# The first node phase of a graph network: two rounds of seven blocks taken side by side

**Trace summary.** The page is one execution under the profiler, slowest core; times in us unless marked ns, Lnnn a source line. Parts: engine busy times, 40 slices in busy tenths (PEclk is TensorE's granted clock), DMA queues, the critical chain, the costliest instruction groups (busy, mean ns, idle before and its releaser), DMA issues. The chain is left out here.

```text
span 13511.5 us, 200613 instructions
## 1 busy us (share of the span) xinstructions
PE 9181.0 (68%) x51550; PEld 7306.8 (54%) x51550; DVE 8151.6 (60%) x20601; ACT 6043.8 (45%) x14838; POOL 6369.4 (47%) x5659
## 2 busy tenths in 40 slices
PE   2366666666666676666727766767777777777766
PEld 1245555554555455555516665556666666666656
DVE  3255555555565666555677765556666666666654
ACT  0155555555555555555510002235555555555542
POOL 0055555555555565555518870024444444444430
PEclk7588888888888888888858886678888888888888
DMA  1122222222222222222325550024444444444443
GB/s 36 51 75 75 79 76 75 78 78 75 79 78 78 80 80 79 79 77 79 80 88 174 174 157 29 28 80 127 128 128 129 130 129 129 128 128 128 128 118 108
DMA packets 1025156, 1301.84 MB, mean 96 GB/s; under 512 B 356442, under 2 KB 662016, under 8 KB 1024516
## 3 DMA queue, kind: packets, MB, share of 16 engines
q1 hardware_dynamic: 773636, 838.93, 19.5%
q0 software_dynamic: 251136, 459.61, 13.6%
HBM read 830.83 MB, written 467.10 MB: 96 GB/s over the span
## 5 line engine op out<-in xcount | busy, mean ns | idle before, releaser
L1593 POOL DMA_INDIRECT conv_src<-conv_table,conv_pair x1872 | 1960.9, 1047 | 2168.3 <-DVE conv_prod L1756 1635.1
L573 POOL DMA_INDIRECT att_srcg<-src_table,att_rec x1680 | 1745.4, 1039 | 2102.1 <-DMA att_rec<-in_att_rec 945.6
L1684 ACT ACTIVATE conv_scaled<-conv_onehot,conv_pair 128x128 f32<-128x128 f32 x5592 | 1659.2, 387 | 1616.2 <-issue 652.2
L573 POOL DMA_INDIRECT att_dstg<-dst_table,att_rec x1680 | 1752.9, 1043 | 560.9 <-issue 557.5
L632 PE MATMUL att_banks<-att_ident,att_ch 128*128 128x128 f32 (+1 forms) x5004 | 788.1, 294 | 1702.5 <-ACT att_chT L721 1365.7
L632 PEld LDWEIGHTS att_banks<-att_ident,att_ch 128*128 128x128 f32 (+1 forms) x5004 | 588.2, 145 | 1938.7 <-ACT att_chT L721 1452.7
L1766 DVE SCALAR_TENSOR_TENSOR conv_acc<-conv_acc,conv_keep,conv_banks 128x320 f32<-128x320 f32 x1856 | 902.7, 507 | 831.1 <-PE conv_banks L1648 651.8
L1626 PE MATMUL conv_banks<-conv_w_last,conv_hid 64*128 64x224 f32 x1858 | 680.8, 451 | 925.9 <-DVE conv_prod L1756 900.2
L839 DVE TENSOR_TENSOR att_ch<-att_wS,att_m 128x512 f32<-128x512 f32 x418 | 288.9, 691 | 1537.9 <-ACT att_wS L713 1217.3
L1639 PE MATMUL conv_banks<-conv_prod,conv_onehot 128*128 128x192 f32 x3712 | 1131.7, 390 | 0.0
L645 PE MATMUL att_banks<-att_w_b,att_chT 128*128 128x224 f32 x3328 | 1068.0, 405 | 0.3
(11 more groups left out here) (339 smaller groups left out, 23049.4 us busy)
## 6 DMA issues: line engine op xcount, KB each, us to landing
agg<-conv_acc SPq DMA_DIRECT2D x928, 288.0 KB, 2.1
attend_msg<-messages SPq DMA_DIRECT2D x520, 320.0 KB, 3.0
messages<-att_msg SPq DMA_DIRECT2D x416, 320.0 KB
conv_pair<-in_conv_rec SPq DMA_DIRECT2D x944, 70.0 KB
att_es<-in_att_es SPq DMA_DIRECT2D x212, 256.0 KB
conv_src<-conv_table,conv_pair POOLq DMA_INDIRECT x1872
out_row<-agg SPq DMA_DIRECT2D x14, 2016.0 KB, 10.0
att_srcg<-src_table,att_rec POOLq DMA_INDIRECT x1680
```

The source lines that it names most:

```text
L573: g.indirect_dma_start(out=rows[slot][:, u, :], out_offset=None, in_=table[:, :], in_offset=bass.IndirectOffsetOnAxis(ap=rec[q][:, UNIT * ...
L1593: g.indirect_dma_start(out=src[q][:, u, 0, :], out_offset=None, in_=x_table[:, :], in_offset=bass.IndirectOffsetOnAxis(ap=ends[q][:, u // ...
L1684: last = s.activation(scaled[h][:, u, d, :], onehot[h][:, u, :], ACT.Copy, scale=geo[q][:, u // 2, u % 2, PLANE_AT[d]:PLANE_AT[d] + 1])
```

**Starting point.**

- median of 3 runs: 13552.98 us
- profiled execution, its own time: 13513.26 us
- its span in the profile: 13511.5 us
- 108 to 610 us: TensorE busy: 201.70 us of 502
- 108 to 610 us: VectorE busy: 112.30 us
- 108 to 610 us: ScalarE busy: 66.19 us
- 108 to 610 us: mean granted clock: 0.58

**Task.**

```python
s, v = _eq_ln(node_input, ln1_w0, ln1_b0, ln1_w1)
src_s = s @ msrc_ws
src_v = jnp.einsum('nud,uk->nkd', v, msrc_wv)
dst_s = s @ mdst_ws + mdst_bs
dst_v = jnp.einsum('nud,uk->nkd', v, mdst_wv)
...
# edges: messages, softmax by destination, sums; second layer; final norms
```

**Patch.** The 14 rounds become 7 turns of two rounds each, called halves 0 and 1. Each half has its own buffers, semaphores and four of the eight PSUM banks; a half's transposes and maps use the same four banks in turn. Since seven maps don't fit four banks, they run as a part of four blocks (LOW) and one of three (HIGH), the second after both keeps of the first. Keeping is one instruction for a whole part in place of one a block. Each engine takes a step of half 0, then the same step of half 1. VectorE forms the next turn's sums, and ScalarE its roots, between the LOW and the HIGH part; the next rows are loaded as soon as the norm has been applied; stores are waited for one turn later. The last turn stands outside the loop. The first two loads are requested ahead of the weights.

```diff
-                with sp.Fori(0, NODE_ITERS) as i:
-                    sp.dma_start(xb[:, :, :], xr[i]).then_inc(x_ready, 16)
-                    hold(sp, sp_passed, (dst_kept, i + 1))
-                    sp.dma_start(dr[i], out2[:, :, :]).then_inc(stored, 16)
-                    hold(sp, sp_passed, (src_kept, i + 1))
-                    sp.dma_start(tr[i], out[:, :, :]).then_inc(stored, 16)
-                    hold(sp, sp_passed, (stored, 32 * i + 32))
+                def load(i, h):
+                    hold(sp, sp_passed, (sem[h]["normed"], i + 1))
+                    sp.dma_start(xb[h][:, :, :], xr[2 * i + 2 + h]).then_inc(sem[h]["x_ready"], 16)
+                def store(i, h):
+                    hold(sp, sp_passed, (sem[h]["dst_kept"], i + 2))
+                    sp.dma_start(dr[2 * i + h], dst[h][:, :, :]).then_inc(sem[h]["dst_stored"], 16)
+                    hold(sp, sp_passed, (sem[h]["src_kept"], i + 2))
+                    sp.dma_start(tr[2 * i + h], src[h][:, :, :]).then_inc(sem[h]["src_stored"], 16)
+                with sp.Fori(0, TURNS - 1) as i:
+                    for h in range(2):
+                        load(i, h)
+                    for h in range(2):
+                        store(i, h)
...
             @block.vector
+                def keep(i, h, r, mapped, kept):
+                    n = r.stop - r.start
+                    wait(dve, h, mapped, i)
+                    p = banks[:, 4 * h:4 * h + n, :]
+                    v.tensor_tensor(dst[h][:, r, 0:S], p[:, :, S:2 * S], bc(bias[:, :], 1, n), ALU.add)
+                    v.tensor_copy(dst[h][:, r, S:FEAT], p[:, :, 2 * S + VD:2 * FEAT]).then_inc(sem[h][kept], 1)
+                def body(i, more):
+                    for h in range(2):
+                        norm(i, h)
+                    for h in range(2):
+                        dve.wait_ge(sem[h]["dst_stored"], 16 * (i + 1))
+                        keep(i, h, LOW, "mapped_low", "dst_low")
+                    if more:
+                        for h in range(2):
+                            sums(i + 1, h)
+                    for h in range(2):
+                        keep(i, h, HIGH, "mapped_high", "dst_kept")
...
             @block.scalar
+                def body(i, more):
+                    for h in range(2):
+                        turned_out(i, h)
+                    for h in range(2):
+                        keep(i, h, LOW, low_ready, "src_low")
+                    if more:
+                        for h in range(2):
+                            root(i + 1, h)
+                    for h in range(2):
+                        keep(i, h, HIGH, high_ready, "src_kept")
...
             @block.tensor
+                with pe.Fori(0, TURNS) as i:
+                    for h in range(2):
+                        turn(i, h)            # waits dst_kept, src_kept of the turn before, and normed
+                    for h in range(2):
+                        wait(pe, h, "turned_sb", i)
+                        maps(i, h, LOW, "mapped_low")
+                    for h in range(2):
+                        hold(pe, pe_passed, (sem[h]["dst_low"], i + 1))
+                        wait(pe, h, "src_low", i)
+                        maps(i, h, HIGH, "mapped_high")
```

More of the change, by code:

```diff
@@ L311, in phase_nodes_in @@
 def phase_nodes_in(nc, x, w, src_table, dst_table):
+    TURNS = NODE_ITERS // 2
+    LOW, HIGH = slice(0, 4), slice(4, NB)
     with ExitStack() as ctx:
@@ L322, in phase_nodes_in, with two @@
         g_v = a.sb("g_v", [VD, 1])
[L323 to L339, removed]
+        def two(name, shape):
+            return [a.sb(f"{name}{h}", shape) for h in range(2)]
+        xb, cs, sq, xn, src, dst = (two(n, [P, NB, FEAT]) for n in ("xb", "cs", "sq", "xn", "src", "dst"))
+        mu, stat, log = two("mu", [P, NB]), two("stat", [P, 2, NB]), two("log", [P, 2, NB])
+        sT, vT = two("sT", [S, NB * P]), two("vT", [VD, NB * P])
+        cleared, ident_ready, zeroed, weights, sp_passed, pe_passed = (a.sem(n) for n in (
+            "cleared", "ident_ready", "zeroed", "weights", "sp_passed", "pe_passed"))
+        names = ("x_ready summed rooted normed turned_pe turned_sb mapped_low dst_low src_low mapped_high dst_kept src_kept "
+                 "dst_stored src_stored chain achain").split()
+        sem = [{n: a.sem(f"{n}{h}") for n in names} for h in range(2)]
+        wait = lambda e, h, n, i: e.wait_ge(sem[h][n], i + 1)
+        xr, tr, dr = (t.rearrange("(i j p) f -> i p j f", j=NB, p=P) for t in (x, src_table, dst_table))
         with nc.Block() as block:
@@ L348, in _ @@
                 n = 0
-                for dst, src in ((w_s[:, 0:S], w["msrc_ws"]), (w_s[:, S:], w["mdst_ws"]), (bias[:, :], spread(w["mdst_bs"])),
-                                 (g_s[:, :], col_of(w["ln1_w0"])), (b_s[:, :], col_of(w["ln1_b0"]))):
-                    sp.dma_start(dst, src).then_inc(weights, 16)
+                for h in range(2):
+                    sp.dma_start(xb[h][:, :, :], xr[h]).then_inc(sem[h]["x_ready"], 16)
+                for to, of in ((w_s[:, 0:S], w["msrc_ws"]), (w_s[:, S:], w["mdst_ws"]), (bias[:, :], spread(w["mdst_bs"])),
+                               (g_s[:, :], col_of(w["ln1_w0"])), (b_s[:, :], col_of(w["ln1_b0"]))):
+                    sp.dma_start(to, of).then_inc(weights, 16)
                     n += 16
@@ L358, in _ @@
                 n += load_kron(sp, weights, w_v, 0, VD, w["mdst_wv"])
-                sp.wait_ge(weights, n)
-                with sp.Fori(0, NODE_ITERS) as i:
-                    sp.dma_start(xb[:, :, :], xr[i]).then_inc(x_ready, 16)
-                    hold(sp, sp_passed, (dst_kept, i + 1))
-                    sp.dma_start(dr[i], out2[:, :, :]).then_inc(stored, 16)
-                    hold(sp, sp_passed, (src_kept, i + 1))
-                    sp.dma_start(tr[i], out[:, :, :]).then_inc(stored, 16)
-                    hold(sp, sp_passed, (stored, 32 * i + 32))
+                for h in range(2):
+                    sp.sem_inc(sem[h]["dst_stored"], 16)
+                    sp.sem_inc(sem[h]["src_stored"], 16)
+                def load(i, h):
[12 more added lines that the diff above has]
+                for h in range(2):
+                    store(TURNS - 1, h)
+                for h in range(2):
+                    sp.wait_ge(sem[h]["dst_stored"], 16 * (TURNS + 1))
+                    sp.wait_ge(sem[h]["src_stored"], 16 * (TURNS + 1))
             @block.vector
@@ L371, in _, with sums @@
                 v = nc.vector
[L372 to L375, removed]
+                def sums(i, h):
+                    c = Chain(dve, sem[h]["chain"], i, 5)
+                    dve.wait_ge(sem[h]["x_ready"], 16 * (i + 1))
+                    eq_norm_sums(v, c, xb[h], mu[h], cs[h], sq[h], stat[h]).then_inc(sem[h]["summed"], 1)
@@ L376, in _, with norm @@
                     c.close()
[L377 to L384, removed]
+                def norm(i, h):
+                    wait(dve, h, "rooted", i)
+                    eq_norm_apply(v, None, xb[h], cs[h], stat[h], xn[h]).then_inc(sem[h]["normed"], 1)
@@ L386, in _ @@
+                dve.wait_ge(weights, 16 * (8 + 2 * D))
+                for h in range(2):
+                    dve.sem_inc(sem[h]["dst_kept"], 1)
+                    sums(0, h)
+                with dve.Fori(0, TURNS - 1) as i:
+                    body(i, True)
+                body(TURNS - 1, False)
             @block.scalar
@@ L389, in _, with root @@
                 s.preload_act_table_set(TABLES)
[L390 to L405, removed]
+                def root(i, h):
+                    c = Chain(act, sem[h]["achain"], i, 1)
+                    wait(act, h, "summed", i)
+                    inverse_root(s, c, stat[h][:, :, :], log[h][:, :, :]).then_inc(sem[h]["rooted"], 1)
+                    c.close()
@@ new lines, in turned_out, with keep @@
+                def turned_out(i, h):
+                    wait(act, h, "turned_pe", i)
+                    for p, cols in turned(banks, S, 4 * h):
+                        s.activation(sT[h][:, cols], p, ACT.Identity, bias=b_s[:, :], scale=g_s[:, :])
+                    for p, cols in turned(banks, VD, 4 * h + 2):
+                        last = s.activation(vT[h][:, cols], p, ACT.Identity, scale=g_v[:, :])
+                    last.then_inc(sem[h]["turned_sb"], 1)
+                def keep(i, h, r, first, kept):
+                    n = r.stop - r.start
+                    first(i, h)
+                    p = banks[:, 4 * h:4 * h + n, :]
+                    s.activation(src[h][:, r, 0:S], p[:, :, 0:S], ACT.Copy)
+                    s.activation(src[h][:, r, S:FEAT], p[:, :, 2 * S:2 * S + VD], ACT.Copy).then_inc(sem[h][kept], 1)
@@ new lines, in low_ready, with high_ready @@
+                def low_ready(i, h):
+                    act.wait_ge(sem[h]["src_stored"], 16 * (i + 1))
+                    wait(act, h, "dst_low", i)
+                def high_ready(i, h):
```

(40 more changed lines are left out.)

**Estimate beforehand.** The prediction took one round's chain, not an engine, to bound the node phase; 13553 us less about 290 us gave 13263 us, and it forecast 13268 us, between 13225 and 13320 us.

**Outcome.** Change in run time: -2.6%.

The changed kernel takes 13192.09 us in the median of 9 runs (13145.20 to 13250.58), beside 13546.39 us for the kernel before (10 runs, 13511.62 to 13590.32): a ratio of 0.9742, 95% interval 0.9719 to 0.9764. That is faster by some 350 us where 285 us were forecast, and outside the stated range, whose lower end was 13225 us.

What follows compares the result with a forecast made beforehand.

Steps and rivals of the forecast that it cites:

- the overlap in the node phase: Node phase: one half fills the other's waits, two rounds falling from 71.6 us to 27.5 us, removing about 290 us.
- The ring of steps that sets a turn's length: Node phase: VectorE's sums, HIGH keeps and norm close a turn at about 25 us (upper clock) or 32 us (lower).
- a busier TensorE has the upper level for longer, but not always: Node phase, TensorE's clock: some 29 us needed a turn at the lower clock, 16 us at the upper; 27.5 us taken.
- Start, drain and transfers: Node phase: first norm at 120 us, last turn about 32 us, end at 317 us; six transfers a turn fit beneath.
- nothing behind the phase's barrier changes: Phases after the node phase: no change in time, so only the node phase's 290 us come off 13553 us.
- the forecast's rival: Node phase: halves wait on each other, turn again 71.6 us, last turn adds code; about 13560 us; within 0.3% chance 0.03.
- The forecast's sum: Whole kernel: 13553 us less 290 us for the node phase gives 13263 us; about 13300 us at the lower clock throughout.

**Why the prediction was right about the phase and wrong about the time.**

**The main cause is the overlap in the node phase, and it was forecast.** Before, one round's chain set the pace: load, sums, norm, transposes, maps, keeps, stores, each waiting for the last, 71.1 us for two rounds. After, two rounds side by side (the halves of a turn) take 26.7 us, and the phase lost 298.5 us of a profiled difference of 380.6 us. The forecast had 27.5 us a turn and about 290 us. Two parts of the change are needed: with the halves one after the other, all else as in the change, a turn took 42.05 us and the phase 111 us more; with loads held back until the stores had landed, and the sums behind them, 43.27 us and 100 us more.

**The ring of steps that sets a turn's length is the one that the forecast drew up.** It had said that VectorE, with two sums, two keeps and the norm behind its second LOW part, can't close a turn before about 25 us at TensorE's upper clock and about 32 us at the lower one, and took 27.5 us. The 0.93 us a block behind the first figure runs from the start of the round's first maps to 448.37 us, where the next block's start; the window of 446 to 448 us has a granted clock of 1.00:

```profile
447.44 0.49 PE L419 MATMUL nin_banks<-nin_w_s,nin_sT 64*128 64x128 f32 x2 [2.46 <-ACT nin_vT L398]
```

In the turn looked at, VectorE worked without a wait from that part, at 243.5 us, to the norm at 254.2 us, and TensorE, which had finished its last map at the lower clock at 253.0 us, waited 2.65 us for it. TensorE does run at both levels within a turn, 1.0 around 234 to 240 us and 0.50 from 242 us on; over the stretch the granted clock is 0.70, where it was 0.58. The forecast that a busier TensorE has the upper level for longer, but not always, held in these runs: TensorE was busy for 40% of the phase's stretch before, for 53% with the loads behind the stores (108 to 418 us), for 63% with the halves one after the other (108 to 430 us) and for 78% after the change, at granted clocks of 0.58, 0.63, 0.64 and 0.70. How much of a turn the upper level would have was a guess, so that 27.5 us came within 0.8 us of the measured 26.7 us is in part luck.

**Start, drain and transfers.** It was said that the phase would end at about 317 us; it ended at 311.5 us. Six transfers a turn do fit beneath: VectorE no longer waits for rows. Three slips of the working carried little weight: a round was read as 35.8 us, where 489 us for 14 rounds make 34.9 us; the forecast of 13268 us is 5 us above its own sum of 13263 us; and the sum started from 13553 us, 7 us above the later median.

**The step that failed is "nothing behind the phase's barrier changes".** The work doesn't, but the place of the code does. The change puts 42 more instructions into VectorE's program ahead of the convolution's loop. The forecast put the later phases at nothing without a reason for it. Before, this engine stood still for about 1.9 us between two products at the head of the loop that need nothing from each other, 28 times, 54.2 us in all; after, never, and the convolution took 4027.7 us in place of 4098.9 us, 71.2 us less. That this is the place of the code and no chance was shown both ways: 42 small memsets put into the unchanged kernel took the waits away and brought it to a ratio of 0.9941 (interval 0.9920 to 0.9961), with 4038.4 us of convolution; 214 put into the changed kernel brought back 28 waits of 54.0 us in all and 4108.6 us. In all six kernels traced, the step in which the loop turns took 20.5 us with the waits and 18.0 to 18.4 us without, 61 to 71 us over 29 turns. The waits lie on the path: VectorE's products release TensorE's next maps (before, 354 waits of 900.2 us in all, L1626 for L1756) and GpSimd's gathers (435 waits of 1635.1 us, L1593 for L1756), so a step's wait is handed on. Without the row a convolution took 4027.7 to 4061.9 us, so a whole phase tells the gain only to some 30 us.

What stands behind it is only partly seen. The wait comes at each return to the loop's head (28 times) and never at the first entry, at a fixed instruction, with "issue" as its cause (nothing that the profile shows). It is there with VectorE's code in its old place and 256 instructions further on, and gone 42 further on. What VectorE waits for, and which other places have the wait, no run shows. The number of packets that the profile's instruction queue moved doesn't go with the waits: in the convolution it was 347 before and 459 after the change, and stayed 347 with the 42 memsets, which took the waits away, and 459 with the 214, which brought them back. Over the whole program, which the forecast's rival expected to have more code to load, that queue moved 366 packets before and 478 after; what time this takes, no run shows.

**The forecast's sum, mended:** 298 us for the phase and 71 us for the convolution make 370 us, and the medians differ by 354 us. The traced runs lie 33 us (before) and 59 us (after) below their kernels' medians, so traces and medians can't be matched more closely than that. The attention phase, whose code moved too, was 11 us longer after the change in the first pair. In the later runs it took 6259 us in the kernel before with 42 memsets and 6322 to 6360 us in the three variants of the changed kernel (with 214 memsets, with the halves one after the other, with the loads held back); the 6259 us are from its kernel's fastest run, 57 us below the median. Whether the difference is the place of code or chance stays open.

**What to carry to other kernels.**

Where no engine is the limit but one round's chain is, a second round in its own buffers and banks, taken step by step beside the first, and next loads and sums taken off the ring were worth about as much each here (111 and 100 us of a phase of 489 us); the new turn can be bounded beforehand from the durations of the old one, at both levels of TensorE's clock (25 and 32 us here, 26.7 us measured). When code is added ahead of a long loop, look at what the later loops lose or gain by lying elsewhere: compare the waits put down to "issue" at the head of each loop, phase by phase (here 54.2 us and none at the second product), before a gain or a loss is credited to the change. A few idle instructions in a place where the engine waits anyway tell the two apart: 42 of them, with no change to the work, brought this kernel to a ratio of 0.9941.

**What the hardware showed that was not expected.**

- A shift of VectorE's program by 42 instructions was worth 0.6% of this kernel (ratio 0.9941), through 28 waits of about 1.9 us in a loop of some 140 us a turn. The steps with the waits lost 61 to 71 us in all where the waits themselves were 54 us.
- In the changed kernel, with TensorE nearly without a pause from 230 to 252 us, the granted clock went from 0.50 to 1.00 for some 7 us and back to 0.50: a fuller engine alone did not keep the upper level.
